# Building the edge-count matrix with grouped one-hots: eight chunks per VectorE comparison, six per ScalarE turn

## What was changed

A group is now eight chunks (four pairs). VectorE makes the eight right one-hots of a group by one `tensor_tensor` of 2 x 300 x 4 elements in bf16: the column numbers, each held four times side by side, against the keys, four side by side and repeated over the columns. Two left one-hots of the group are made by VectorE in the same way (128 x 2 elements); ScalarE makes six squares one by one and turns all six by one Relu. VectorE makes the sides of the next group and then adds the four banks of the present group, one after another. There are eight PSUM banks instead of four. A loop turn is 8 pairs (16 chunks), and there are 51 turns instead of 34. Right and left operands are read by TensorE at a step of 4 and (for VectorE's left ones) 2 elements. Buffers are laid into tiles that are free by then, and keys and rows are stored as bf16 as well.

```diff
-UB = 12
+UB = 8
+GB = 4
+VB = 2
...
-        share = ps("share", 4)
-        flag_bank, = ps("flag_bank", 1)
+        share = ps("share", 2 * GB)
...
+            chain.step(nc.gpsimd.tensor_copy(iota_wide[:, :, :], iota_b[:, :].unsqueeze(2).to_broadcast([P, KW, 4])))
+            chain.step(nc.gpsimd.tensor_copy(place_wide[:, :, :], place.unsqueeze(2).to_broadcast([P, P, VB])))
...
+            chain.step(nc.vector.tensor_copy(low_b, low[:, :]))
+            nc.vector.tensor_scalar(key_b, key[:, :], float(-MID), None, ALU.add).then_inc(keys_ready, 1)
...
-                if by_vector(q):
-                    nc.vector.tensor_scalar(left[:, q.slot(LH), 1, :], place, low[:, bass.ds(q.value(2) + 1, 1)], None, ALU.is_equal)
-                for n in range(2):
-                    nc.vector.tensor_scalar(right[:, q.slot(RH), n, :], iota_b[:, :], key[:, bass.ds(q.value(2) + n, 1)], None,
-                                            ALU.is_equal).then_inc(right_ready, 1)
...
+            def sides(g):
+
+                nc.vector.tensor_tensor(left_by_vector[:, g.slot(), :, :], place_wide[:, :, :],
+                                        low_b[:, bass.ds(g.value(2 * GB) + SB, VB)].unsqueeze(1).to_broadcast([P, P, VB]),
+                                        ALU.is_equal)
+                keys = key_b[:, bass.ds(g.value(2 * GB), 2 * GB)].rearrange("p (h c) -> p h c", c=4)
+                nc.vector.tensor_tensor(right[:, g.slot(), :, :, :], iota_wide[:, :, :].unsqueeze(1).to_broadcast([P, 2, KW, 4]),
+                                        keys.unsqueeze(2).to_broadcast([P, 2, KW, 4]), ALU.is_equal).then_inc(right_ready, 1)
...
-                for j in range(UB):
-                    q = Num(j, k, UB)
-                    right_sides(q + 2)
-                    (q + 1).count(dve, mm_done)
-                    (q + 1).count(dve, column_sums)
...
+                for j in range(UB // GB):
+                    sides(Num(j + 1, k, UB // GB))
+                    for i in range(GB * j, GB * j + GB):
+                        q = Num(i, k, UB)
+                        (q + 1).count(dve, mm_done)
+                        (q + 1).count(dve, column_sums)
+                        window = cols[:, :, bass.ds(first[2 * i], WP)]
+                        nc.vector.tensor_tensor(window, share[i][:, 0:KW].rearrange("p (t w) -> p t w", w=WP), window,
+                                                ALU.add).then_inc(column_sums, 1)
...
+                for n in range(SB):
+                    nc.scalar.activation(square[:, g.slot(), n, :], place, ACT.Square, bias=low[:, bass.ds(g.value(2 * GB) + n, 1)],
+                                         scale=-1.0).then_inc(squares_ready, 1)
...
+                nc.scalar.activation(left[:, g.slot(), :, :], square[:, g.slot(), :, :], ACT.Relu, bias=one[:, :],
                                      scale=-1.0).then_inc(left_ready, 1)
...
+                    for n in range(2 * GB):
+                        lhs = left[:, j, n, :] if n < SB else left_by_vector[:, j, :, n - SB]
+                        ins = nc.tensor.matmul(share[j * GB + n // 2][:, 0:KW], lhs, right[:, j, n // 4, :, n % 4],
+                                               start=n % 2 == 0, stop=n % 2 == 1)
```

More of the change, by code:

```diff
@@ L257, in build_counts @@
 def build_counts(nc, t, v, counts):
-    RH, LH = 3, 3
+    SB = 2 * GB - VB
     KW = NT * WP
@@ L280, in build_counts @@
         one = sb("one", [P, 1])
-        right = sb("right", [P, RH, 2, KW], BF16)
-        square = sb("square", [P, 3, 2, P], BF16)
-        left = sb("left", [P, LH, 2, P], BF16)
-        share = ps("share", 4)
-        flag_bank, = ps("flag_bank", 1)
-        flat = sb("flat", [P, 3, NC], I32)
+        iota_wide = sb("iota_wide", [P, KW, 4], BF16)
+        place_wide = sb("place_wide", [P, P, VB], BF16)
+        left = sb("left", [P, 2, SB, P], BF16)
+        share = ps("share", 2 * GB)
+        flag_bank = share[2 * GB - 1]
+        flat = sb("flat", [P, 3, NC], I32)
+        right = (flat[:, :, :].rearrange("p a n -> p (a n)").bitcast(BF16)[:, 0:2 * GB * 2 * KW]
+                 .rearrange("p (g h n c) -> p g h n c", g=2, h=2, c=4))
+        square = key[:, :].bitcast(BF16)[:, 0:2 * SB * P].rearrange("p (g s n) -> p g s n", g=2, s=SB)
+        key_b = src_cols[:, :].bitcast(BF16)[:, 0:NC]
+        low_b = src_cols[:, :].bitcast(BF16)[:, NC:2 * NC]
         test = sb("test", [P, 2, NC], BF16)
         iota_i = test[:, 0, 0:2 * KW].bitcast(I32)
+        left_by_vector = test[:, 1, 0:2 * P * VB].rearrange("p (g n c) -> p g n c", g=2, c=VB)
         worst = sb("worst", [P, 4])
@@ L298, in build_counts @@
         place = iota_b[:, MID:MID + P]
-        def by_vector(q):
-            return q.slot(3) == 2
         cols = counts[:, 0:NT * NA].rearrange("p (t n) -> p t n", n=NA)
@@ L381, in _ @@
             chain.step(nc.vector.scalar_tensor_tensor(key[:, :], src_tile[:, :], float(WP), pair_rel[:, :], ALU.mult, ALU.add))
-            nc.vector.tensor_scalar(key[:, :], key[:, :], float(-MID), None, ALU.add).then_inc(keys_ready, 1)
+            chain.step(nc.vector.tensor_copy(low_b, low[:, :]))
+            nc.vector.tensor_scalar(key_b, key[:, :], float(-MID), None, ALU.add).then_inc(keys_ready, 1)
             dve.wait_ge(keys_ready, 1)
@@ L406, in _ @@
             chain.step(nc.vector.tensor_tensor(v.odd[:, :], worst[0:1, 0:1], gap_flag[:, 0:1], ALU.max))
-            def right_sides(q):
-                if by_vector(q):
-                    nc.vector.tensor_scalar(left[:, q.slot(LH), 1, :], place, low[:, bass.ds(q.value(2) + 1, 1)], None, ALU.is_equal)
-                for n in range(2):
-                    nc.vector.tensor_scalar(right[:, q.slot(RH), n, :], iota_b[:, :], key[:, bass.ds(q.value(2) + n, 1)], None,
-                                            ALU.is_equal).then_inc(right_ready, 1)
-            right_sides(Num(0))
-            right_sides(Num(1))
+            def sides(g):
[5 more added lines that the diff above has]
+                                        keys.unsqueeze(2).to_broadcast([P, 2, KW, 4]), ALU.is_equal).then_inc(right_ready, 1)
+            sides(Num(0))
             with dve.Fori(0, TB) as k:
@@ L422, in _ @@
                     skip_runtime_bounds_check_because="bounded above by the min, below by the node numbers")
-                for j in range(UB):
-                    q = Num(j, k, UB)
-                    right_sides(q + 2)
-                    (q + 1).count(dve, mm_done)
-                    (q + 1).count(dve, column_sums)
-                    window = cols[:, :, bass.ds(first[2 * j], WP)]
-                    nc.vector.tensor_tensor(window, share[j % 4][:, 0:KW].rearrange("p (t w) -> p t w", w=WP), window,
-                                            ALU.add).then_inc(column_sums, 1)
+                for j in range(UB // GB):
[7 more added lines that the diff above has]
+                                                ALU.add).then_inc(column_sums, 1)
         @block.scalar
@@ L435, in _, with squares, one_hot, step @@
             act.wait_ge(keys_ready, 1)
[L437 to L450, removed]
+            def squares(g):
+                (g - 1).count(act, left_ready)
+                for n in range(SB):
+                    nc.scalar.activation(square[:, g.slot(), n, :], place, ACT.Square, bias=low[:, bass.ds(g.value(2 * GB) + n, 1)],
+                                         scale=-1.0).then_inc(squares_ready, 1)
+            def one_hot(g):
+                act.wait_ge(squares_ready, g.value(SB) + SB)
+                if g.c > 1:
+                    act.wait_ge(mm_done, (g - 1).value(GB))
+                nc.scalar.activation(left[:, g.slot(), :, :], square[:, g.slot(), :, :], ACT.Relu, bias=one[:, :],
                                      scale=-1.0).then_inc(left_ready, 1)
-            def step(q):
-                squares(q + 1)
-                one_hot(q)
+            def step(g):
+                squares(g + 1)
+                one_hot(g)
             squares(Num(0))
-            for j in range(UB):
+            for j in range(UB // GB):
                 step(Num(j))
             with act.Fori(0, TB - 1) as k:
-                for j in range(UB):
-                    step(Num(UB + j, k, UB))
+                for j in range(UB // GB):
+                    step(Num(UB // GB + j, k, UB // GB))
         @block.tensor
@@ L469, in _ @@
             with pe.Fori(0, TB) as k:
[L470 to L478, removed]
+                for j in range(UB // GB):
+                    g = Num(j, k, UB // GB)
+                    pe.wait_ge(right_ready, g.value() + 1)
+                    (g + 1).count(pe, left_ready)
+                    for n in range(2 * GB):
+                        lhs = left[:, j, n, :] if n < SB else left_by_vector[:, j, :, n - SB]
+                        ins = nc.tensor.matmul(share[j * GB + n // 2][:, 0:KW], lhs, right[:, j, n // 4, :, n % 4],
+                                               start=n % 2 == 0, stop=n % 2 == 1)
```

(2 more changed lines are left out.)

## The program it belongs to

```python
agg = jax.ops.segment_sum(msgs, dst, num_segments=N_NODES)      # msgs = x[src]
cnt = jax.ops.segment_sum(jnp.ones((src.shape[0],), x.dtype), dst, num_segments=N_NODES)
agg = agg / jnp.maximum(cnt, 1.0)[:, None]
```

## The kernel as it stood

| what | value |
|---|---|
| time, median of 3 (lowest to highest) | 2446.9 us (2444.63 to 2451.02) |
| profiled execution, time and span | 2448.82 us, 2446.7 us |
| mean granted TensorE clock | 0.879 of full speed |
| VectorE busy, whole span | 1422.9 us (58%) |
| ScalarE busy, whole span | 1041.5 us (43%) |
| start of one build-loop turn to the next, VectorE | 296.28 to 308.19 us: 11.91 us |
| right one-hots (L414), 820 | 204.7 us busy |
| window adds (L429), 408 | 191.0 us busy |
| squares on ScalarE (L442), 682 | 237.9 us busy |
| Relu turns on ScalarE (L450), 408 | 187.4 us busy |

### One profiled run, no edit

The page is one execution under the profiler, slowest core; times in us unless marked ns, Lnnn a source line. Parts: engine busy times, 40 slices in busy tenths (PEclk is TensorE's granted clock), DMA queues, the critical chain, the costliest instruction groups (busy, mean ns, idle before and its releaser), DMA issues. The chain is left out here.

```text
span 2446.7 us, 49651 instructions
## 1 busy us (share of the span) xinstructions
PE 1731.9 (71%) x10854; PEld 1138.0 (47%) x10854; DVE 1422.9 (58%) x4461; ACT 1041.5 (43%) x3014; POOL 1036.0 (42%) x1355
## 2 busy tenths in 40 slices
PE   1666666579988799999888466566666666666654
PEld 0111111146644465666555355555565555655553
DVE  8888888543355465333355455555555555555554
ACT  3888888433345443222211133333333333333333
POOL 3000000232234343101011577777777777777773
PEclk9999999999999899999999777877767788677786
DMA  2000000110011121110122544444444444444441
GB/s 72 0 0 0 0 0 0 32 40 25 26 42 43 42 58 48 28 33 28 37 73 81 164 124 137 137 136 138 136 138 138 136 137 137 135 134 137 137 124 52
DMA packets 148866, 188.67 MB, mean 77 GB/s; under 512 B 25795, under 2 KB 117316, under 8 KB 148804
## 3 DMA queue, kind: packets, MB, share of 16 engines
q0 software_dynamic: 38784, 105.96, 15.3%
q1 hardware_dynamic: 110020, 82.00, 10.6%
HBM read 162.82 MB, written 25.04 MB: 77 GB/s over the span
## 5 line engine op out<-in xcount | busy, mean ns | idle before, releaser
L1201 POOL DMA_INDIRECT counts<-keys_values,a_index x808 | 797.0, 986 | 250.1 <-issue 223.1
L759 PE MATMUL z_bank<-y_parts,counts 128*128 128x384 bf16 x3750 | 676.0, 329 | 5.7 <-issue 5.7
L1290 PE MATMUL acc_bank<-counts 128*128 128x136 f32 x1616 | 340.2, 373 | 380.1 <-DVE counts L1404 347.2
L1290 PEld LDWEIGHTS acc_bank<-counts 128*128 128x128 f32 x1616 | 286.8, 259 | 420.9 <-DVE counts L1404 383.0
L759 PEld LDWEIGHTS z_bank<-y_parts,counts 128*128 (+1 forms) x3750 | 369.5, 99 | 239.4 <-issue 17.9
L1396 DVE TENSOR_TENSOR counts<-aq_bank,counts 128x512 f32<-128x512 f32 x202 | 139.7, 691 | 404.2 <-DMA counts<-keys_values,a_index 390.1
L476 PE MATMUL share_build<-right_build,left_build 128*128 128x300 bf16 x816 | 276.8, 443 | 128.6 <-DVE right_build L414 98.0
L1232 ACT ACTIVATE counts<-a_clipped 128x32 f32<-128x32 f32 x202 | 46.3, 229 | 663.5 <-DVE a_clipped L1409 663.5
L1271 PE MATMUL aq_bank<-counts 128*128 128x128 bf16 x2424 | 245.7, 275 | 18.2 <-DMA a_beta<-in_L_gnn_beta 14.6
L442 ACT ACTIVATE square_build<-iota_b_build,low_build 128x128 bf16<-128x128 bf16 x682 | 237.9, 387 | 2.1
L1271 PEld LDWEIGHTS aq_bank<-counts 128*128 128x128 bf16 x2424 | 222.9, 129 | 32.7 <-issue 18.3
(11 more groups left out here) (155 smaller groups left out, 2080.7 us busy)
## 6 DMA issues: line engine op xcount, KB each, us to landing
counts<-group_rel_rows SPq DMA_DIRECT2D x34, 768.0 KB, 4.9
counts<-keys_values,a_index POOLq DMA_INDIRECT x808
self_term<-s_out SPq DMA_DIRECT2D x150, 64.0 KB, 1.6
s_in<-self_term SPq DMA_DIRECT2D x150, 64.0 KB, 1.8
residual<-x_in SPq DMA_DIRECT2D x75, 64.0 KB, 1.6
counts<-query_parts SPq DMA_DIRECT2D x34, 96.0 KB, 2.2
x_in<-in_x SPq DMA_DIRECT2D x50, 64.0 KB, 1.8
x_in<-residual SPq DMA_DIRECT2D x50, 64.0 KB, 1.8
```

The source lines that it names most:

```text
L759: ins = nc.tensor.matmul(z_bank[k.slot()][:, 0:YW], lhs, y3[(p - 1) % 2][:, s, :], start=s == 0, stop=s == NT - 1)
L1201: nc.gpsimd.indirect_dma_start(rows_kv[:, j, c, :], None, v.kv, bass.IndirectOffsetOnAxis(index[:, j, c:c + 1], 0)).then_inc(gathered[j], 16)
L1290: ins = nc.tensor.matmul(acc_bank[ga.slot()][:, 0:TW], pick[:, s2.slot(3), c, :], msg[:, s2.slot(3), c, :], start=j == 2 and c == 0, stop= ...
```

## Forecast, written ahead of the run

VectorE was taken to bound the build loop: groups at 3.43 us against 3.37 lose 6 us over 102 groups, loop edges 4, preparation about 1. Sum 2447 + 11 = 2458 us, 8 times in 10 between 2432 and 2486.

## On the chip

Run time went up by 2.9%.

The changed kernel takes 2519.0 us (2515.64 to 2520.48, 8 runs) against 2446.43 us (8 runs): ratio 1.0292, 95% interval 1.0281 to 1.0303. That is 73 us slower, where 11 us were forecast.

A forecast was written before the change was run, and what follows sets the result against it.

The forecast's parts named there:

- The comparison: VectorE's merged one-hots in the build loop: 1.31 us for a group's eight right sides instead of 1.64, 0.21 for left ones.
- a dependent add starts 0.04 us after its predecessor's end: VectorE's adds in the build loop: three in four cost 0.51 us instead of 0.38, 0.39 us back per group.
- Register work between the adds: Slow-side risk for VectorE's adds in the build loop, named without a size of its own.
- The loop edge: Build loop turns: 51 edges with 16 register loads instead of 24; unchanged if all loads, 28 us if fixed, 4 taken.
- ScalarE cannot set the pace: Build loop: ScalarE gets less to do, six squares and one turn per four pairs instead of 6.7 and four.
- The forecast's way to a faster kernel: Build loop: adds do not pay for waits, 0.38 us each, group 3.04 us, kernel 2418 us; chance of faster 0.2.

## Looking back

### Why the prediction was wrong

**Main cause: the window adds on VectorE now stand directly behind one another, and each waits for the one before.** Before, two comparisons stood between two adds, so the wait was over before the next add's turn came. After, three of four adds wait for the end of their predecessor, then for the release of the wait, and then for the step that sets the register address: idle time of 0.22 us each on average (67.7 us over 306 adds), besides the 0.09 us by which neighbours overlap otherwise. The adds of a loop turn of eight pairs rose from 3.04 to 4.96 us, 1.92 us in 51 turns, or 98 us. With an instruction of the comparison set between the adds the gaps vanished and the kernel took 2425.7 us; with the waits for the add before left out inside a group (which windows that don't overlap allow; the counts then land in the wrong columns) it took 2350.6 us; with the change as it is, 2519.0 us.

**The comparison was priced rightly.** Forecast were 1.31 us for the right sides of a group and 0.21 for the left ones, by the time of an earlier bf16 instruction with two sources; measured are 1.32 and 0.20 to 0.21. The rate is (1.401 - 0.286) / (2400 - 256) = 0.52 ns an element, with the keys four side by side and the repeat outside. The Trainium skill, page "VectorE: DVE Perf Modes", section "What auto-detection actually checks", says that a two-source operation gets at best two elements a cycle, and that if all tensors are 16-bit with adjacent elements. The trace agrees as to the form: 0.52 ns with all in bf16, while a two-source instruction of the preparation with an int32 source took 1.09 us for 896 elements against 0.63. The saving is 0.64 us a turn, 33 us in all, and it is in the total. Cut into four pieces set between the adds, the comparison costs 4 x 0.38 = 1.52 us a group, still 0.12 us less than the 1.64 us of before. Of the 20 us by which that kernel beats the one before, an estimate from the rows gives 12 us to this and 14 us to its shorter loop edges (41.6 us of idle time instead of 55.5), less small losses.

**The step that failed is the term "a dependent add starts 0.04 us after its predecessor's end".** It priced the four adds of a group at 3 x 0.51 + 0.38 = 1.91 us; they take 2.48 on average (4.96 / 2). The difference, 0.57 us in 102 groups, is 58 us of the 61 by which the forecast of 2458 us missed. The mechanism was seen and its direction was right; the size came from two steps of the preparation whose addresses and wait values are constants. Register work between the adds was named as a risk, but put at nothing in the sum. Inside the loop the wait for the add before is an instruction of its own on VectorE's sequencer (0.02 us), the step that sets the address from a register (0.05 us) comes behind it, and only then the add. With the address steps taken out for three of four adds (fixed windows, so that the counts land in the wrong columns) and all waits kept, the gap was 0.104 us and the kernel took 2476.8 us: of the usual gap of 0.20 us, 0.10 us is the address step, and the release itself costs 0.10 us in the loop. The Trainium skill, page "Advanced Engine Details and Errata", section "Sequencer Loop", distinguishes instructions that go into the engine's queue and wait there from control instructions that the sequencer carries out itself. The trace agrees in so far as the wait and the address step are records of the sequencer there, and as, without the waits inside a group, three address steps ran from 295.13 to 295.74 us while VectorE was still at the comparison (294.71 to 296.33 us); no run here shows the queue itself.

**The loop edge came close.** The forecast took 4 us more for 51 edges instead of 34, between "unchanged" and 28; the idle time there rose from 55.5 to 62.4 us, 7 us. The load of the registers takes 1.60 us for 24 values and 1.10 us for 16, so that all loads together took nearly the same: 34 x 1.60 = 54 us before, 51 x 1.10 = 56 us after.

**That ScalarE cannot set the pace was right.** Its Relu turns waited 174.2 us for TensorE in the build.

**The forecast's way to a faster kernel was not taken by this change.** The forecast gave 2418 us if the adds kept 0.38 us each. Without the waits inside a group they do keep it, and the kernel takes 2350.6 us: 67 us better still, as the edge disappears with the waits. But the kernel as changed has those waits.

**TensorE's clock was not foreseen, and did not matter.** In the build of the profiled execution it fell from 2.4 to 1.2 GHz (granted 0.51 of full in the stretch), with TensorE waiting for VectorE's right sides for 239.6 us. The products of a group end 1.65 or 2.9 us before the first add that reads them, and the build without waits inside a group is the fastest at a granted clock of 0.50. Three launches of the changed kernel with a mean clock of 0.876 to 0.883 took 2518.87 to 2520.48 us, no less than the five with 0.772 to 0.776 (2515.64 to 2519.90 us).

Left open: the third add in the first group of each turn starts 0.32 us, not 0.20, after its predecessor's end. That is at most 51 x 0.12 = 6 us. The extra time lies between the wait and the address step, and it isn't there with fixed windows; no run separates its reason.

### What to carry to other kernels

Merging small instructions can put dependent ones side by side that the old order kept apart: count the waits between neighbours after the change, and keep an independent piece of work between an instruction and the one that waits for it, even if the merged instruction must be cut again (four pieces cost VectorE little here: 4 x 0.38 us instead of 1.32, and the kernel gained 93 us over the uncut one). Price a dependent step by a row of the same kind, with its register address and in its loop, not by a step with constants. A busy total doesn't show such a loss: VectorE's in the build went from 349.3 to 344.5 us while the build grew by 71 us; the idle time ahead of a group does.

### What the runs showed of the hardware that was not expected

A wait that is still open also holds back what stands behind it in the instruction stream. At the loop edge stand a branch and one load of the window starts into registers (24 values before, 16 after; least, median and largest duration in ns):

```profile
L420 DVEq TENSOR_LOAD <-starts_build x34: 1599/1602/1864, 43.9 to 437.4; - x34
L426 DVEq TENSOR_LOAD <-starts_build x51: 1096/1099/1366, 44.6 to 511.6; - x51
```

The edges left VectorE idle for 62.4 us in all while the last add of a turn waited for the one before, for 41.6 us with a piece of comparison behind that add, and for 0.2 us when only the first add of a group had to wait for another. In the changed kernel a load starts 0.48 us after the last add of a turn has started (306.54 and 306.06 us), and VectorE idles until it is done. Without the waits inside a group a load ran from 293.20 to 294.30 us, while the four adds of 293.00 to 294.81 us were still being executed. That the edge of the kernel before (55.5 us) could be hidden in the same way is likely, but it wasn't tried.

The granted clock in the build loop of the profiled execution was 1.00 in the kernel before, 0.51 after the change, 1.00 with the comparison between the adds, 1.00 with fixed windows and 0.50 without waits inside a group; the median times were 2446, 2519, 2426, 2477 and 2351 us. The two don't go together. Nor does a kernel always get the same clock: the mean over a launch was 0.772 to 0.776 in five launches of the changed kernel and 0.876 to 0.883 in three, at the same time within 0.2%. No run here shows why the clock stays up in one launch and not in another.
